# Queries and keys of an attention stage as two fp32r parts instead of three bf16 parts, with head pairs in two row tiles of TensorE

### What is the reference?

```python
x = x + 0.5 * ffn(layernorm(x), W_gate, W_up, W_down)
x = x + attn(layernorm(x))
x = x + 0.5 * ffn(layernorm(x), W_gate, W_up, W_down)

# attn:
q, k, v = split(clip(x @ w_qkv.T, -8, 8))
q, k = layer_norm(q) * q_ln_w + q_ln_b, layer_norm(k) * k_ln_w + k_ln_b
scores = einsum('bqhd,bkhd->bhqk', q, k) * 16 ** -0.5
scores = where(causal, scores + slopes[:, None, None] * (key - query), -inf)
attn = einsum('bhqk,bkhd->bqhd', softmax(scores), v) @ w_out.T
```

### What does the change do?

Each row of q and k is now two fp32r parts, with three part products instead of six. A head needs 48 + 4 rows for the maximum and 54 for the scores, so two heads stand in the two halves of the partitions (`RG` = 64), and their matmuls go to two row tiles and two PSUM banks. The maximum is masked by two accumulating half-height bf16 matmuls per head and block, and VectorE reduces one unit (two banks, both heads of a pair, sometimes several blocks) with one instruction: 19 units a quad (20 in the first step) instead of 48 blocks. The masking of the scores is also two half-height matmuls instead of one full one. `ring_a` has two slots of two banks, `ring_b` keeps three banks, and the outputs one bank instead of two. The position bias rows are copied once from DRAM to DRAM at the start, and the maxima are split in two parts.

```diff
-PARTS = 3
+PARTS = 2
-Q_RUNS = ((0, 3), (0, 2), (0, 1))
-K_RUNS = ((0, 1), (0, 1), (0, 1), (1, 1), (1, 1), (2, 1))
-N_PAIRS = 6
+Q_RUNS = ((0, 2), (0, 1))
+K_RUNS = ((0, 1), (0, 2))
+N_PAIRS = 3
-N_BIAS = 4 * PARTS
+N_BIAS = 2 * PARTS
+RG = P // 2
...
+EARLY_UNITS = [(((0, 0),), (0, 1)), (((1, 0),), (0, 1))] + pairs_of(2, 0) + pairs_of(3, 0)
+WIDE_UNITS = [u for t in range(HT, NT) for u in pairs_of(t, 0)]
+LATE_UNITS = [(((5, 1),), (0, 1))] + pairs_of(6, 1) + pairs_of(7, 1)
...
-        parts = place("parts", [P, 2, DT, 2, PARTS, 2 * P], BF16, A)
+        parts = place("parts", [P, 2, DT, 2, PARTS, 2 * P], F32R, A)
-        rows = place("rows", [P, SLOTS, 2, QH, S], BF16, B)
+        rows = place("rows", [P, SLOTS, 2, 2, S], F32R, B)
...
-        ring_a, ring_b, o_ps = bank[0:3], bank[3:6], bank[6:8]
+        ring_b, o_ps = bank[4:7], bank[7]
...
+            for dst, src in zip(bias_scr, (bias_q, bias_k)):
+                sp.dma_start(dst.rearrange("g a r j t -> (g a r j) t"),
+                             src.rearrange("g a r j t -> (g a r j) t")).then_inc(bias_moved, 16)
...
+            def max_unit(r, unit, slot):
+                chunks, js = unit
+                blocks = [(c, j) for c in chunks for j in js]
+                for i, (c, j) in enumerate(blocks):
+                    t, half, width, diag = chunk(*c)
+                    for a in range(2):
+                        own = slice(a * RG, a * RG + ROW_MAX)
+                        ins = pe.matmul(ring_ps[:, 2 * r + a, i * width:(i + 1) * width],
+                                        rows[own, slot, 0, j, t * P:(t + 1) * P],
+                                        rows[own, slot, 1, j, half * HALF:half * HALF + width],
+                                        start=True, stop=not diag)
+                    for k in range(2 if diag else 0):
+                        for a in range(2):
+                            own = slice(a * RG, (a + 1) * RG)
+                            ins = pe.matmul(ring_ps[:, 2 * r + a, (i + 1) * width - P:(i + 1) * width],
+                                            steps[own, k, :], mask[own, k, :], start=False, stop=k == 1)
...
-                args = (ps[:, 0:width], k_rows[0:N_ROWS, slot, h, kt * P:(kt + 1) * P],
-                        q_rows[0:N_ROWS, slot, h, q0:q0 + width])
-                ins = pe.matmul(*args, start=True, stop=not diag)
-                if diag:
-                    ins = pe.matmul(ps[:, 0:P], ident_b[:, :], mask[:, :], start=False, stop=True)
+                own, j = slice(h % 2 * RG, h % 2 * RG + N_ROWS), h // 2
+                ins = pe.matmul(ps[:, 0:width], rows[own, slot, 1, j, kt * P:(kt + 1) * P],
+                                rows[own, slot, 0, j, q0:q0 + width], start=True, stop=not diag)
+                for k in range(2 if diag else 0):
+                    own = slice(h % 2 * RG, (h % 2 + 1) * RG)
+                    ins = pe.matmul(ps[:, 0:P], mask[own, k, :], steps[own, k, :], start=False, stop=k == 1)
...
                 if kt == 0:
-                    atleast(pe, oT_done, s * 2 + (b - 1 + 2 * (u // NG)))
+                    atleast(pe, oT_done, s * 2 + (b + 2 * (u // NG)))
...
-                    if diag is None:
-                        dve.reduce_max(maxp[:, h, c:c + 1], ps[:, 0:width], AX_X).then_inc(ring_a_used, 1)
-                    else:
...
-                        dve.tensor_tensor_reduce(masked[:, (parity + k) % RING, 0:width], ps[:, 0:width],
-                                                 masks[:, HALF - width:HALF], 1.0, MASKED, ALU.add, ALU.max,
-                                                 maxp[:, h, c:c + 1]).then_inc(ring_a_used, 1)
+                    reduce_unit(ring_ps[:, 2 * r:2 * r + 2, :], what)
```

More of the change, by code:

```diff
@@ L67, with chunk, pairs_of @@
 LN_INSIDE = {(0, 0): 1, (0, 1): 2, (1, 0): 5}
[L70 to L74, removed]
+def chunk(t, half):
+    diag = t // HT == half
+    return t, half, (t % HT + 1) * P if diag else HALF, diag
+def pairs_of(t, half):
+    return [(((t, half),), (j,)) for j in range(2)]
+EARLY_UNITS = [(((0, 0),), (0, 1)), (((1, 0),), (0, 1))] + pairs_of(2, 0) + pairs_of(3, 0)
+WIDE_UNITS = [u for t in range(HT, NT) for u in pairs_of(t, 0)]
+LATE_UNITS = [(((5, 1),), (0, 1))] + pairs_of(6, 1) + pairs_of(7, 1)
+FIRST_UNITS = EARLY_UNITS + WIDE_UNITS + [(((4, 1),), (0, 1))] + LATE_UNITS
+ZIP_UNITS = LATE_UNITS + EARLY_UNITS[1:]
+UNITS = [(((0, 0), (4, 1)), (0, 1))] + [u for i in range(len(WIDE_UNITS)) for u in WIDE_UNITS[i:i + 1] + ZIP_UNITS[i:i + 1]]
+UNITS += ZIP_UNITS[len(WIDE_UNITS):]
+assert len(UNITS) == 19 and len(FIRST_UNITS) == 20
 KEY_GROUPS = [(b, kt, max(b * HALF, kt * P), kt // HT == b) for b in range(2) for kt in range((b + 1) * HT)]
-NC = len(MAX_CHUNKS)
 NG = len(KEY_GROUPS)
@@ L89, in groups_of, with reduce_work @@
     return [p - LAG for p in range(NG) if (s > 0 or p >= LAG) and (s < NQ or p < LAG)]
+def reduce_work(unit):
+    chunks, js = unit
+    return 2 * len(chunks) * len(js) * chunk(*chunks[0])[2] / 960 + 0.14
 def steps_of(s):
     uses = [[[] for _ in range(QH)] for _ in range(NG)]
+    if s < 0:
+        uses[0][0] = [("max", u) for u in FIRST_UNITS]
+        return uses
     width = [(b + 1) * HALF - q0 for b, kt, q0, diag in KEY_GROUPS]
-    work = [3 + (2 * width[p - LAG] + 3 * width[p - LAG - 1]) / HALF / 5 for p in range(NG)]
-    if s < NQ - 1:
[L101 to L107, removed]
+    work = [0.6 + 1.6 * width[p - LAG] / HALF for p in range(NG)]
+    fixed = [0.0] * NG
+    if s > 0:
+        fixed[OUT_PLACE[0]] += 0.8
+        fixed[OUT_PLACE[1]] += 0.8
+        fixed[0] += 0.9
+    if s < NQ - 1:
+        units = list(UNITS)
+        if s == 0:
+            uses[0][0] += [("max", u) for u in units[:WHILE_MOVED]]
+            units = units[WHILE_MOVED:]
         first = LAG if s == 0 else 0
-        total, count, given = sum(work[first:]), len(chunks), 0
+        whole = sum(reduce_work(u) for u in units) + sum(fixed[first:])
+        due = given = 0.0
         for p in range(first, NG):
[L111 to L114, removed]
+            due += whole * work[p] / sum(work[first:])
+            given += fixed[p]
+            mine = []
+            while units and (given + reduce_work(units[0]) / 2 <= due or p == NG - 1):
+                given += reduce_work(units[0])
+                mine.append(("max", units.pop(0)))
+            for i, use in enumerate(mine):
+                uses[p][2 * (2 * i // len(mine))].append(use)
     if 0 <= s < NQ:
@@ L125 @@
 MAX_PLACE = 1
-EARLY = QH * HT
-EARLY_QUERIES = EARLY + QH * (NT - HT)
+EARLY = len(EARLY_UNITS)
 EARLY_FROM = 4
-WHILE_MOVED = 12
-MAX_BEHIND = 3
+WHILE_MOVED = 5
+MAX_BEHIND = 2
 def n_uses(s):
@@ L178, in macaron_block @@
         ident = place("ident", [P, P], F32)
[L179 to L182, removed]
+        steps = place("steps", [P, 2, P], BF16)
+        mask = place("mask", [P, 2, P], BF16)
         lnw = place("lnw", [P, 2, DT], F32)
@@ L232, in macaron_block @@
         aT_lo = place("aT_lo", [P, 2, DT, P], F32R, B + 4 * KB)
-        bank = [ctx.enter_context(nc.psum_tensor(f"bank{i}", [P, 512], F32)) for i in range(8)]
+        ring_ps = ctx.enter_context(nc.psum_tensor("ring_ps", [P, 4, 512], F32))
+        bank = [ring_ps[:, i, :] for i in range(4)]
+        bank += [ctx.enter_context(nc.psum_tensor(f"bank{i}", [P, 512], F32))[:, :] for i in range(4, 8)]
         gate_ps, up_ps, y_ps = bank[0:2], bank[2:4], bank[4:8]
@@ L240, in macaron_block @@
         qk_ps, qkT_ps = [bank[0:2], bank[2:4]], bank[6:8]
-        v_ps = bank[4:6] + bank[3:4]
-        ring_a, ring_b, o_ps = bank[0:3], bank[3:6], bank[6:8]
[L244 to L250, removed]
+        v_ps = bank[4:6]
+        ring_b, o_ps = bank[4:7], bank[7]
+        wide_b = ring_b + bank[2:4]
+        proj_ps, attnT_ps = bank[4:6], bank[2:4]
+        lnT_ps[4] = [bank[i] for i in (6, 1, 7, 0)]
+        qk_scr = nc.dram_tensor("qk_scr", (DT, 2, PARTS, P, S), F32, kind="Internal").ap()
+        max_scr = nc.dram_tensor("max_scr", (2, PARTS, 2, 2, NT, P), F32, kind="Internal").ap()
+        bias_scr = [nc.dram_tensor(f"bias_scr{i}", (NQ, 2, n, 2, S), F32, kind="Internal").ap()
+                    for i, n in enumerate((N_BIAS, N_BIAS + PARTS))]
         ident_loaded = sem("ident_loaded")
@@ L372, in use_of @@
             raise ValueError(use)
-        constants = ((ident_b, ident_b_in), (mask, mask_in), (masks, masks_in), (lnw, ln_w), (lnb, ln_b))
+        constants = ((steps, steps_in), (mask, mask_in), (maxp, floor_in), (lnw, ln_w), (lnb, ln_b))
         V_LEAD = len(v_ps)
-        n_rows_dma = len(Q_RUNS) + len(K_RUNS) + 2
+        n_rows_dma = 2 * (len(Q_RUNS) + len(K_RUNS) + 2)
+        for kind in range(-1, NQ):
+            assert kind == NQ - 1 or n_uses(kind) % 2 == 0
         early = [use for place in steps_of(-1) for uses in place for use in uses][:EARLY]
@@ L423, in _, with load_rows @@
             sp.dma_start(xn[:, :, :], w_out).then_inc(raw_out_in, 16)
```

(76 more changed lines are left out.)

191 lines of the change are left out of this document (71 added, 120 removed).

### Where does the old version spend its time?

How to read it: one execution, slowest core, us unless ns; L and a number is a source line. 1 busy time by engine, 2 the same in 40 slices (tenths; PEclk the granted TensorE clock), 3 DMA queues, 4 the chain that set the end, 5 groups by cost and what they waited for, 6 DMA issues and landing times.

```text
span 783.8 us, 13017 instructions
## 1 busy us (share of the span) xinstructions
PE 742.0 (95%) x4024; PEld 496.8 (63%) x4024; DVE 480.4 (61%) x1144; ACT 365.1 (47%) x717; POOL 40.4 (5%) x73
## 2 busy tenths in 40 slices
PE   4999999999999787999998899999899999999998
PEld 3788887888888641343433344343388788888886
DVE  6643366445678889888877688881177543453443
ACT  4433334334076800576666567678824433333331
POOL 4000010000222020000000000000011000000000
PEclk9999999999999995899999899999999999999999
DMA  6223622322012587606426072501002223223241
GB/s 248 82 80 109 252 81 82 120 80 80 1 54 81 162 203 110 99 17 101 78 37 112 6 110 45 72 1 45 0 2 81 81 80 119 82 82 119 81 134 54
DMA packets 36287, 67.89 MB, mean 87 GB/s; under 512 B 12443, under 2 KB 26611, under 8 KB 34419
## 3 DMA queue, kind: packets, MB, share of 16 engines
q1 hardware_dynamic: 36232, 67.19, 32.4%
HBM read 55.84 MB, written 8.59 MB: 82 GB/s over the span
## 4 chain that ended last, share of the span: by engine, by line
PE 76%; DMA 9%; DVE 7%; SPq 4%; issue 2%; ACT 1%; POOL 1%; DVEq 0%
PE bank L527 18%; PE bank L528 18%; PE bank L529 18%; PE bank L697 7%; PE bank L685 7%; DMA rows<-bias_k 6%; PE bank L655 6%; SPq L433 3%; DVE maxp L1145 2%; PE bank L687 1%; DVE masked L1151 1%; DMA qk_scr<-parts 1%; DVE qk L1080 1%; DVE qk_stat L1084 1%; DMA raw<-w_ffn 1%
## 5 line engine op out<-in xcount | busy, mean ns | idle before, releaser
L924 ACT ACTIVATE probs<-bank 128x512 f32<-128x512 f32 (+3 forms) x384 | 166.5, 496 | 118.3 <-PE bank L687 85.3
L655 PE MATMUL bank<-rows 108*128 108x512 bf16 (+3 forms) x384 | 129.3, 352 | 21.2 <-DMA rows<-bias_k 9.7
L527 PE MATMUL bank<-xnT_hi,gu_hi 128*128 128x512 f32 x352 | 139.8, 397 | 2.4 <-DVE xnT_lo L977 2.1
L528 PE MATMUL bank<-xnT_lo,gu_hi 128*128 128x512 f32 x352 | 139.4, 396 | 0.0
L529 PE MATMUL bank<-xnT_hi,gu_lo 128*128 128x512 f32 x352 | 139.2, 396 | 0.0
L1151 DVE CUSTOM_DVE_ANT_0 masked<-bank,masks 128x128 f32<-128x128 f32 (+3 forms) x256 | 119.8, 486 | 31.0 <-PE bank L655 27.7
L685 PE MATMUL bank<-rows 111*128 111x512 bf16 (+3 forms) x384 | 121.4, 336 | 1.9 <-DMA rows<-max_scr 0.9
L1018 DVE TENSOR_TENSOR hid<-bank,silu 128x512 f32<-128x512 f32 x44 | 30.4, 692 | 102.0 <-PE bank L529 96.5
L1145 DVE TENSOR_REDUCE maxp<-bank 128x1 f32<-128x512 f32 x128 | 86.6, 686 | 6.6 <-PE bank L655 5.2
L839 ACT ACTIVATE hid_hi<-hid 128x512 fp32r<-128x512 f32 x44 | 27.8, 632 | 129.0 <-DVE hid L1018 129.0
L685 PEld LDWEIGHTS bank<-rows 111*128 111x128 bf16 x384 | 37.2, 98 | 76.0 <-ACT probs L924 57.3
(11 more groups left out here) (88 smaller groups left out, 870.8 us busy)
## 6 DMA issues: line engine op xcount, KB each, us to landing
raw<-w_ffn SPq DMA_DIRECT2D x44, 768.0 KB, 4.3
rows<-qk_scr SPq DMA_DIRECT2D x51, 128.0 KB
qk_scr<-parts SPq DMA_DIRECT2D x4, 1536.0 KB, 7.1
raw_qkv<-w_qkv SPq DMA_DIRECT2D x1, 3072.0 KB, 11.2
rows<-qk_scr SPq DMA_DIRECT2D x7, 384.0 KB
v_quad<-v_aug SPq DMA_DIRECT2D x8, 336.0 KB, 10.4
x_tok<-x SPq DMA_DIRECT2D x8, 256.0 KB, 5.4
y<-x_tok SPq DMA_DIRECT2D x8, 256.0 KB, 3.6
```

The source lines that it names most:

```text
L527: pe.matmul(dst, a_hi, b_hi, start=start, stop=False)
L528: pe.matmul(dst, a_hi, b_lo, start=False, stop=False)
L655: ins = pe.matmul(ps[:, 0:width], q_rows[0:ROW_MAX, next_slot, h, t * P:(t + 1) * P], k_rows[0:ROW_MAX, next_slot, h, j * HALF:j * HALF + ...
L924: act.activation(probs[:, u % 3, h, 0:width], bank_b(s, u, h)[0][:, 0:width], ACT.Exp).then_inc(probs_done, 1)
```

### What were the times without the change?

| | before |
|---|---|
| runs | 786.72 us median of 3 (782.11 to 788.72) |
| span of the profiled execution | 783.8 us |
| TensorE busy | 742.0 us, 95% |
| VectorE busy | 480.4 us, 61% |
| ScalarE busy | 365.1 us, 47% |
| maximum matmuls L655 | 384, 129.3 us |
| score matmuls L685, L687 | 384 and 256, 121.4 and 55.3 us |
| value matmuls L697 | 768, 82.4 us |
| maxima L1145, L1151 | 128 and 256, 86.6 and 119.8 us |
| exponentials L924 | 384, 166.5 us |

### What happened to the run time?

New time over old: 1.0411, so slower.

The changed kernel takes 817.02 us (median of 5 runs, 815.05 to 833.15), the kernel before 786.72 us (median of 5 runs). The ratio is 1.0411, with a 95% interval of 1.0366 to 1.0455: 30 us slower. The profiled execution of the changed kernel is the slow one of its five: its span is 831.4 us, where the other four have 813.3 to 817.7. The other 6 us lie earlier. The mean granted clock agrees: 0.950 to 0.954 in the four other executions, 0.924 in the profiled one, and by calculation 0.941 without the stretch at its end, so the four had some 17 us less of half clock before it.

What follows compares the result with a forecast made beforehand. TensorE's order was taken to set the attention's pace, VectorE close behind; minus 38 us in seven steps, 4 at the first maxima, 2 from the third part, plus 1 for the bias copy: minus 43, 744 us, 8 in 10 between 718 and 775.

Steps and rivals of the forecast that it cites:

- Two matmuls side by side in two row tiles: TensorE in the attention's steps: paired maximum and score matmuls run side by side, both halve, minus 7.9 us a quad.
- 34 us a quad: Starting time of a quad in the attention's steps, from 75 of a quad's 24 exponentials in 105 us.
- 28.5 us a quad: Expected quad time with boundary waits, 5.5 us less, over seven steps computing maxima and scores together: minus 38 us.
- The doubled and new masking matmuls: TensorE in the attention's steps: extra masking matmuls add about 1.5 us a quad.
- The waits at a quad's boundary: Attention's steps, between quads: waits included in the expected 28.5 us a quad.
- TensorE's order sets the pace, with VectorE close behind: Attention's steps: TensorE busy 33.6 of 35 us, VectorE 29.0, ScalarE 24.0, so TensorE's order bounds a quad.
- VectorE's 28 us a quad: VectorE in the attention's steps: 29 instructions fewer a quad save 4.4 us, from 28 us to 24.
- Four us at the first maxima: First maxima, before quad 0, run at VectorE's pace: 28 instructions fewer save 4 us.
- two from the third part: The third part's work on VectorE and ScalarE falls away, saving about 2 us.
- one lost to the bias copy: The bias copy at the kernel's start costs about 1 us.
- The strongest way to the other side: Attention: unoverlapped halves, fp32r loads, masks, single output bank, clock: 2 us more a quad, about 800 us; slower: 0.06.

### Why was the prediction wrong?

Forecast were 744 us and a gain of 43 us; measured were 817.0 us against 786.7. **The loss has two causes: about 18 of the 30 us are TensorE's clock at half level (with longer waits) after the quad boundaries, and the other 13 come from bf16 masking matmuls that stand behind fp32r matmuls. The gain that was forecast was never there: without the row waits and without masks the changed kernel is 11 us ahead, not 43.** With the row transfers made small, so that there is no wait at a boundary, the changed kernel took 791.3 us and the kernel before 777.9; a full-clock quad took 31.6 against 30.2 us. With the masks left out as well they took 754.8 and 766.1 us.

- Two matmuls side by side in two row tiles were to halve the maximum and score matmuls, minus 7.9 us a quad: this step failed by most. Pairs do overlap (two scores of 512 columns take 0.49 us together), but with no masks in either kernel a quad fell only from 29.1 to 29.8 us to 28.2, by 1 to 1.6 us, and that includes VectorE's saving. A part of the freed time turned into waiting: in 64 us TensorE's weight loads waited 22.9 us for ScalarE's exponentials, in the kernel before 15.6. What else holds the quad stays open.
- The sum started from 34 us a quad, read from a stretch of 105 us that holds the one long interval of 37.5 us. The seven intervals have a mean of 31.9 us, and without waits for rows most are 30.2. That 28.5 us a quad is nearly what the changed kernel takes without masks (28.2) or with bf16 operands (28.4) is luck: a start 2 to 4 us too high and a saving far too large. From 31.9 us, the same 28.5 would have been a gain of 24 us in seven steps, not 38.
- The doubled and new masking matmuls were to cost about 1.5 us a quad: the second step that failed. All masks together are worth 3.4 us a quad in the changed kernel and about 0.9 in the one before, so 2.5 us were added. Where its own work set TensorE's time, a 512-column score with its masks took 0.52 to 0.55 us, in the kernel before 0.27. With bf16 operands and all masks in place a quad took 28.4 us.
- The waits at a quad's boundary were taken over as they were, at full clock: the third step that failed. The idle stretch in front of the rows grew from 1.2 to 1.6 us to 2.2 to 2.8, and the clock fell behind each one, for 61 us in the steps of the profiled execution (some 45 in the usual ones, by their mean clock) where the kernel before has 10. With matmuls put into that stretch the clock stayed at full level behind these waits and the quads took 34.5 us, 2.9 of them those matmuls'.
- TensorE's order sets the pace, with VectorE close behind: right in part. ScalarE's and VectorE's waits end on TensorE, but TensorE's loads also wait for ScalarE, and less matmul time shortened a quad by little.
- VectorE's 28 us a quad were to fall to 24: right. The maxima fell from 206.4 to 171.6 us in all, 4.4 us a quad, but a faster VectorE did not shorten the quads of the changed kernel.
- Four us at the first maxima and two from the third part, one lost to the bias copy: not seen; the first transfer of maxima moved from 308.5 to 307.6 us.
- The strongest way to the other side named the masks, the clock, and halves that don't overlap, and put them at 2 us a quad and 800 us, with a chance of 6 in 100. The masks and the clock were what happened, at more than twice the price; the halves do overlap. Its single output bank was not tried.

Not settled: about 5 of the 13 us lie behind the last maxima and weren't taken apart, and why the half clock lasts longer in the changed kernel was not isolated. With the rows 2 us later the kernel before waited 3.3 us at a boundary, longer than the changed one, and its half clock was 31 us in all.

### What carries over to other kernels?

Before a kernel's matmuls are made denser, look at TensorE's idle stretches that stay: when the work between them shrinks or changes, the waits can grow past what the clock bears. Here each wait of 2.2 to 2.8 us cost about 4 us more in clock: 26 us for four of them, 9.6 of these the waits. Keep the matmuls that accumulate into one block in one operand type, or measure a pair of them first; the small bf16 matmuls behind fp32r ones cost far more here than their columns. When two things are suspected, take each away alone: here either alone gave back all that the quads had lost at full clock, and a theory of one cause would have been accepted on half the evidence. And before a term is taken off an engine's time, ask what the others will then wait for: here 7.9 us of matmul time a quad, taken off on paper, bought 1 to 1.6. Read a quad's time from the intervals themselves: an average over a stretch with one long step was 2 us too high.

### What was not expected of the hardware?

- Fp32r matmuls with bf16 ones between them in a row tile: the bf16 weight load started 0.32 us after a 512-column fp32r score, and at the same moment as a bf16 score of that size. Between fp32r matmuls alone the loads did overlap: without masks a load of 0.29 us for two scores starts at 397.62 us, while the score from 397.51 to 397.83 still runs.
- The granted clock fell to half behind every idle stretch of TensorE of 2.2 to 3.9 us in the steps. In the kernel before it held through three of four waits of 1.2 to 1.6 us; behind the longest it fell for 3.4 us. It came back after 3.4 to 10.2 us in the kernel before and its variants, and after 3.4 to 17.1 us in the row-tiled kernel and its variants.
- The fourth interval is 2 to 7 us longer than its neighbours in all kernels but one: 37.5 us before, 41.2 changed. There the program's loop starts again at its head, which is a likely reason but was not tried, and TensorE has gaps that the profile calls issue, 3.2 and 2.0 us in the kernel before. In the changed kernel without masks, the one with the fewest instructions, the interval is 28.2 us like the others.
